# The skip term of a state-space layer: two scaled copies on ScalarE, or one product on POOL

### What does this kernel compute?

```python
x_conv = silu(causal_conv(x_in))                       # [B, 256, L]
dA  = exp(dt[..., None] * A)                           # 16 states per channel
dBx = dt[..., None] * Bm[:, :, None, :] * x_conv[..., None]
h = dA_t * h + dBx_t;  y_t = einsum('ben,bn->be', h, C_t)   # for every token
y = ys + x_conv * D                                    # x_conv * D is the skip term
y = y * silu(z)
out = einsum('ble,de->bld', y, W_out)
```

### What was edited?

For chunks 2 to 15 the two copies on ScalarE are no longer issued. POOL writes the same term into ysum with one multiplication over both halves (128x1024 elements, D broadcast along the tokens), in front of the addition of state 0, so behind the product of state 0. The semaphore skip_done now counts 4 copies of chunks 0 and 1 and one product per later chunk. Since xc is read one iteration later than before, ScalarE's first copy into xc of chunk X waits for the skip product of chunk X - 2, which used the same buffer. POOL waits for the projection "out" that read the buffer of ysum two chunks earlier.

```diff
@@ x_copy (ScalarE)
                 if h == 0:
                     act.wait_ge(du_done, at(X - 1, 2, 0))
+                if h == 0 and X > 2:
+                    act.wait_ge(skip_done, X - 1 + SUMS_ON_PE)
                 act.wait_ge(x_filled, at(X, 2, h + 1))
@@ skip_term (ScalarE)
             def skip_term(F, A, p, h):
+                if not summed_on_pe(F):
+                    return
                 if A is not None and h == 0:
                     act.wait_ge(a_filled, a_count(A, "out"))
@@ add (POOL)
                 if n == 0:
-                    pool.wait_ge(skip_done, at(S, 2, 2))
+                    pool.wait_ge(a_filled, a_count(S - 2, "out"))
+                    pool.tensor_tensor(ysum[:, q], xc[:, q],
+                                       pc("skip_d").unsqueeze(2).to_broadcast([P, HALVES, TOK]), ALU.mult)\
+                        .then_inc(skip_done, 1)
+                    pool.wait_ge(skip_done, S + 1 + SUMS_ON_PE)
                 else:
                     pool.wait_ge(add_done, at(S, NSTATE, n))
```

### Where does the old version spend its time?

The page is one execution under the profiler, slowest core; times in us unless marked ns, Lnnn a source line. Parts: engine busy times, 40 slices in busy tenths (PEclk is TensorE's granted clock), DMA queues, the critical chain, the costliest instruction groups (busy, mean ns, idle before and its releaser), DMA issues.

```text
span 1742.2 us, 30837 instructions
## 1 busy us (share of the span) xinstructions
PE 1633.6 (94%) x11560; PEld 1214.1 (70%) x11560; DVE 1495.6 (86%) x2288; ACT 1506.5 (86%) x2313; POOL 1270.5 (73%) x711
## 2 busy tenths in 40 slices
PE   6778699999999999999999999999999998999997
PEld 2334467777777777777777777777777776777886
DVE  6999998998989899998989899998989999994321
ACT  5566689999999999999999999999999999986652
POOL 0644688897969789797979889797978979893000
PEclk8989899999999999999999999999999999999999
DMA  4212111121112122121211121121202112110000
GB/s 169 80 55 67 35 52 49 56 68 44 62 44 65 33 62 61 50 67 44 63 37 57 55 62 62 44 62 44 68 31 65 60 50 62 49 50 1 7 1 13
DMA packets 47172, 91.62 MB, mean 53 GB/s; under 512 B 5424, under 2 KB 5424, under 8 KB 46768
## 3 DMA queue, kind: packets, MB, share of 16 engines
q1 hardware_dynamic: 47024, 89.66, 16.3%
HBM read 84.92 MB, written 4.72 MB: 51 GB/s over the span
## 4 chain that ended last, share of the span: by engine, by line
ACT 38%; PE 33%; DVE 17%; issue 9%; POOL 4%; DVEq 0%; ACTq 0%; POOLq 0%
PE y_ps L404 11%; ACT hid L876 7%; ACT decay L867 7%; DVE state L1387 5%; ACT L876 5%; DVE in_ps L1380 5%; ACT L867 4%; PE a_ps L553 3%; PE a_ps L429 3%; DVE du L1437 3%; PE h_ps L392 3%; POOL state L1584 2%; PE h_ps L394 2%; PE h_ps L393 2%; ACT km L905 2%
## 5 line engine op out<-in xcount | busy, mean ns | idle before, releaser
L1584 POOL TENSOR_TENSOR state<-state,c_all 128x1024 f32<-128x1024 f32 x256 | 628.8, 2461 | 231.7 <-DVE state L1387 229.9
L1387 DVE TENSOR_TENSOR_SCAN state<-decay,in_ps 128x1024 f32<-128x1024 f32 x256 | 584.3, 2283 | 26.1 <-ACT decay L867 9.8
L1597 POOL TENSOR_TENSOR ysum<-ysum,state 128x1024 f32<-128x1024 f32 x224 | 538.8, 2405 | 20.8 <-DVE ysum L1406 2.4
L404 PEld LDWEIGHTS y_ps<-w2s,hid 128*128 128x128 f32 x4096 | 492.3, 192 | 57.1 <-issue 35.5
L404 PE MATMUL y_ps<-w2s,hid 128*128 128x128 f32 x4096 | 514.4, 277 | 10.0 <-DVE acc L1371 8.0
L867 ACT ACTIVATE decay<-dt,par 128x504 f32<-128x504 f32 x512 | 336.1, 705 | 13.9 <-DVE state L1387 12.6
L1380 DVE TENSOR_TENSOR in_ps<-b_ps,du 128x1024 f32<-128x1024 f32 x256 | 313.3, 1224 | 28.1 <-PE b_ps L595 25.4
L876 ACT ACTIVATE hid<-h_ps,par 128x512 f32<-128x512 f32 x256 | 177.5, 693 | 77.2 <-PE h_ps L394 75.7
L876 ACT ACTIVATE hid<-f_ps,par 128x512 f32<-128x512 f32 x256 | 177.6, 694 | 5.5 <-PE f_ps L394 4.8
L1371 DVE SCALAR_TENSOR_TENSOR acc<-y_ps,par,acc 128x128 f32<-128x128 f32 x448 | 124.8, 341 | 63.3 <-PE y_ps L404 63.3
L595 PE MATMUL b_ps<-bc,select_r 128*128 128x512 f32 x256 | 141.1, 551 | 24.5 <-DVE in_ps L1380 24.4
(11 more groups left out here) (143 smaller groups left out, 2655.6 us busy)
## 6 DMA issues: line engine op xcount, KB each, us to landing
c_all<-c_rows SPq DMA_DIRECT2D x256, 256.0 KB, 3.2
xt<-x_t SPq DMA_DIRECT2D x16, 256.0 KB, 2.7
ctxs<-ctx_t SPq DMA_DIRECT2D x16, 256.0 KB, 3.9
xtok<-x_tok SPq DMA_DIRECT2D x16, 256.0 KB, 4.3
out<-acc SPq DMA_DIRECT2D x16, 256.0 KB, 3.5
hid<-w SPq DMA_DIRECT2D x1, 2048.0 KB, 9.7
w2s<-w SPq DMA_DIRECT2D x1, 2048.0 KB, 14.1
par<-params SPq DMA_DIRECT2D x1, 1005.5 KB, 4.9
```

What stands on the lines that cost most here:

```text
L404: mm = pe.matmul(y_ps[:, t * P:(t + 1) * P], hid[:, u % HID_RING, t * P:(t + 1) * P], w2s[:, u * D:(u + 1) * D], start=j == 0, stop=j == H ...
L1387: dve.tensor_tensor_scan(state_of(S, n).rearrange("p h t -> p (h t)"), decay[:, n % DECAY_RING].rearrange("p h t -> p (h t)"), in_ps[:].re ...
L1584: pool.tensor_tensor(h, h, c_all[:, n % C_RING, :].unsqueeze(1).to_broadcast([P, HALVES, TOK]), ALU.mult).then_inc(prod_done, 1)
L1597: pool.tensor_tensor(ysum[:, q], ysum[:, q], state_of(S, n), ALU.add).then_inc(add_done, 1)
```

### How long did it take before?

| | |
|---|---|
| time, median of 3 runs | 1744.12 us (1743.72 to 1746.12) |
| the profiled execution's own time | 1743.97 us |
| its span in the profile | 1742.2 us |
| PE busy | 1633.6 us (94%) |
| ScalarE (ACT) busy | 1506.5 us (86%), 2313 instructions |
| VectorE (DVE) busy | 1495.6 us (86%) |
| POOL busy | 1270.5 us (73%), 711 instructions |
| POOL products (L1584) | 256, mean 2461 ns |
| POOL additions (L1597) | 224, mean 2405 ns |
| largest shares of the chain that ended last | ACT 38%, PE 33%, DVE 17% |

### Did it help?

About level: a run takes 0.17% more time than it did.

Over 20 runs each, the kernel after took 1749.07 us (1746.63 to 1751.61) and the kernel before 1745.72 us (1743.72 to 1748.38): a ratio of 1.0017, 95% interval 1.0011 to 1.0024. The forecast was a small gain, 1743.5 us. The profiled execution of the kernel after took 1749.62 us, that of before 1743.97 us.

What follows compares the result with a forecast made beforehand. The prediction took TensorE and the feed-forward chain around it to set the pace (PE busy 94% of the span). Its sum was 1744.1 - 0 + 0 us, with a small gain: 1743.5 us, range 1738 to 1750 us.

Steps and rivals of the forecast that it cites:

- The copies on ScalarE are worth nothing: ScalarE loses 28 copies, 19.9 us of busy time; removal mostly lengthens waits for TensorE: 0 us, up to 0.7 us per iteration.
- POOL's product is absorbed by the wait for the third scan: POOL gains 14 products of 2.38 us, 33 us; its 6.37 us idle before the third scan takes the delay: 0 us.
- The new wait of ScalarE's copy into xc: ScalarE's x copy waits for POOL's skip product, work of half an iteration earlier: costs nothing.
- The gate would be stretched beside POOL's addition, and that would stay hidden: VectorE's gate, 1.20 us median, 2.37 us at most, runs beside POOL's shifted first addition; expected hidden by waits for TensorE.
- the way to the other side: Slower case: VectorE's gate cost on the path in each of 14 chunks, 14 x 1.17 = 16 us, giving 1760 us.
- That idle time takes the whole delay: POOL's 6.37 us idle before the third scan absorbs the 2.4 us shift; from the third product on, 0 us.
- The final small gain: Small gain put on the whole kernel after the summed terms, taking 1744.1 us to 1743.5 us.

### Why was the prediction wrong?

**The main cause.** The kernel became 3.35 us slower because in two of the fourteen changed chunks, the first and the last, POOL's instructions, shifted back by the new product, ran beside VectorE's expert choice (a chain of operations of 0.19 us each on 128x32 elements), and VectorE's small tensor_tensor operations were held until POOL's running instruction ended. In the first, one more operation of 0.19 us was held than before, for 2.28 us, and the third scan fell back by 1.74 us. In the last, one lasted 1.80 us; the scan fell back by 1.62 us, TensorE waited 2.40 in place of 0.80 us, and its granted clock fell to a mean of 0.63 for 4.6 us, so that the gates of chunks 14 and 15 stood 2.56 us further apart. With these two chunks put back on ScalarE the kernel took 1744.80 us against 1744.64 us before; with these two alone on POOL it took 1748.48 us; with all fourteen on POOL, but POOL's second product in these two chunks held back until the choice was over, it took 1744.77 us against 1744.77 us. The measured 1749.07 us lies inside the range that I gave, 1738 to 1750 us, but near its end and on the side that I had not forecast; no term of the sum stood for what happened.

**The copies on ScalarE are worth nothing: right.** I read from one iteration that each of the two copies is followed by a wait for TensorE, 1.04 and 0.66 us (the first of them three instructions behind its copy, not two). After the change these waits are 1.55 and 1.28 us. With the skip term left out altogether the kernel took 1746.71 us against 1744.64 us (ratio 0.9998 to 1.0016): no gain. The size in busy time was off: I took 28 x 0.712 = 19.9 us, and ScalarE's busy time fell by 14.7 us. Its instructions overlap at their ends in the profile: the row of 0.69 us from 1069.15 us was followed by the copy at 1069.73 us and that by the next instruction at 1070.35 us, and with the copy gone the same two stood 0.66 us apart in place of 1.20 us, which is 0.54 us for a copy of 0.71 us.

**POOL's product is absorbed by the wait for the third scan: right in the twelve chunks between.** That wait shrank from 6.4 to 4.7 us, and from the gate of chunk 2 to that of chunk 14 the distance grew by 0.05 us in 1190 us. The size was off: the product took 1.90 us, not 2.38 us, so 14 of them are 27 us of POOL, not 33 us. The new wait of ScalarE's copy into xc did not show either: ScalarE's idle time in front of these copies is 21.6 us in the whole run (20.2 us before), all of it ended by TensorE.

**The gate would be stretched beside POOL's addition, and that would stay hidden: right.** It went from 1.20 to 2.86 us in the median. VectorE's wait for the router's logits behind it shrank from 2.25 to 0.57 us in a steady iteration, which is the same 1.7 us. That the gate fell between two POOL instructions before was only half of it: it came first, and POOL's product beside it took 3.22 us in place of 2.38 us. My price for the way to the other side, 1760 us, took that cost to come on the path in every chunk; it came in none.

**The step that failed: "That idle time takes the whole delay, so everything from the third product on keeps its time."** It asked only whether POOL itself had room, and it asked it of one steady iteration for all fourteen. POOL had room in the first and last one too: its waits for the third scan there were still 4.42 and 4.64 us. The runs showed in its place that the third scan itself came late, by 1.74 and 1.62 us against the gate, and took the third product with it. What was not asked is which VectorE operations POOL's product and addition now lie beside. In a steady iteration the logits come late enough: the choice's first tensor_tensor starts 5.03 us behind the gate (1001.27 - 996.24), and POOL's second product ends 5.09 us behind it (1001.33; it was 3.44 us before), so in the rows the two overlap by 0.06 us, and the operation kept its 0.19 us. The same holds in all twelve iterations between: the operation starts 4.68 to 5.04 us behind the gate, the product ends 0.04 to 0.08 us later, and nothing is held. In the first changed chunk POOL's three instructions start with the gate, because they wait for VectorE's join of chunk 1, and run until 7.74 us behind it, while the choice's first tensor_tensor starts 3.51 us behind the gate. In the last chunk the choice's first tensor_tensor starts 4.19 us behind the gate (1495.86 - 1491.67), while the product runs until 5.95 us behind it (1497.62). In the kernel before the product ended there 4.25 us behind the gate, just as that operation started (4.17 us). The row that would have warned was in the trace of the kernel before: in the first such iteration a 128x32 operation lasted 2.30 us in place of 0.19 us. With the gate I had priced this collision for one operation and not for its neighbours. The final small gain, 0.6 us, had no row behind it.

**What stays open.** The distances between gates add up to 4.3 us (1.77 + 2.56), the medians differ by 3.35 us, with an interval of 1.9 to 4.2 us (0.0011 and 0.0024 of 1745.72), and with copies and product together in chunks 2 to 15 they differed by 5.7 us. Single executions also differ in their start: at the gate of chunk 0, ahead of all that was changed, the traces of the kernel after and of the five other kernels run lie from 0.19 us ahead of the kernel before to 2.25 us behind it, and there is one trace of each. What the missing copies change in TensorE's stretches (from the gate of chunk 2 to that of chunk 14 the kernels with missing copies differ by -0.26 to +0.56 us) was not followed up.

### What carries over to other kernels?

When work moves to POOL, look at what VectorE does beside it, operation by operation, and above all at chains of tiny ones with two inputs in SBUF: here one of 0.19 us was held for nearly a whole POOL instruction of 2.36 us. A mean over a steady pipeline hides this; read the first and the last iteration of the moved work as well, since other stages are missing there and the engines meet at other moments. Where they collide, letting POOL wait until VectorE's chain is over can be cheaper than letting it start.

### What did the runs show of the hardware?

**A hold looks like work.** The held operation of the expert choice shows as busy for 1.80 to 2.30 us, not as idle, and ends 0.04 to 0.05 us behind POOL's instruction. That is why VectorE's busy time grew by 22.1 us with the same instructions. Only operations with two tensors in SBUF were held in these rows: the 128x32 tensor_tensor and the gate. A tensor_reduce (0.19 us at 201.34 us, while POOL's addition ran) and the scan with one operand in PSUM (2.29 us) kept their time. The Trainium skill ("SBUF — State Buffer", Who interferes with whom) states that a VectorE instruction with two SBUF inputs contends with a GpSimd (POOL) instruction that reads SBUF, that the pair of ports which they share is an exclusive lock and the order of issue decides who blocks, and that a tensor_reduce does not contend on trn2. The traces agree with all three; for the order, POOL's product at 203.43 us held the operation issued at 203.56 us until it ended.

**It holds in both directions.** In the steady iteration POOL's addition ended at 998.03 us, the gate issued at 996.24 us ended at 999.11 us (1.08 us later), and POOL's next product, shown from 997.98 us, took 3.35 us in place of 2.38 us. In the kernel before the gate issued first, at 993.56 us, and kept its 1.20 us; POOL's product from 993.78 us took 3.22 us.

**A short hold on VectorE lowered TensorE's clock.** A wait of 2.40 us, followed by a short matmul and another of 0.62 us, was followed by a granted clock of 0.63 in the mean. With waits of 0.80 and 0.61 us in the kernel before it stayed at 1.00. All seven traces split the same way: in the three in which POOL's product holds the expert choice in this iteration, the first wait is 2.39 to 2.41 us and the clock 0.63 to 0.65 over the 4.6 us behind it, and in the four without that hold the wait is 0.79 or 0.80 us and the clock 1.00. The Trainium skill ("TensorE: Matmul & The Clock Gate", Part 1) names 1.2 GHz as the level of an idle engine. A mean of 0.63 fits a part of the stretch at that level, and 16 matmuls took 2.89 us in it, against 2.02 us at 1.00.

**A product with a broadcast column is shorter on POOL.** 128x1024 times one value per partition and half took 1.90 us, times a row of 512 per partition 2.38 us. The second also writes over its own input, so the kind of operand is not the only difference.
